# Setup of a convolution and state-space kernel: zero blocks on ScalarE, GpSimd's work put behind the kernel chain, lag products summed by sign on TensorE, tokens queued behind the Toeplitz loads

## The chip, the cores and the metric

One Trainium2 chip, all 8 cores, one batch element of the input on each. The time is device microseconds of the slowest core, from launch to the last instruction. Profiles are of one execution, read on the slowest core (core 4 here), and their times count from the start of that core's span.

## What is computed

```python
B, C, F, T = 8, 64, 161, 400        # H = F = 161 state-space channels, N2 = 32 states
# S4D over the 64 values of c, for each (t, f)
A = -exp(log_A_real) + 1j*A_imag; dtA = A*exp(log_dt)
Cbar = (C_re + 1j*C_im)*(exp(dtA) - 1)/A
K = 2*real(einsum('hn,hnl->hl', Cbar, exp(dtA*arange(L))))        # the kernel: 64 lags per f
y = causal_convolution(u, K) + u*Dskip; y = gelu(y)
y = Wout @ y + bout; y = y[:H]*sigmoid(y[H:])
x = y + x
g = sigmoid(conv1x1(layernorm(x, w0, b0), Wg, bg))
x = conv1x1(x, Wi, bi)
out = conv3x1(layernorm(x*g, w1, b1), Wc, bc)                     # taps over f
```

## The kernel before

Each core takes its 400 time steps as four chunks of 100 tokens. A chunk passes through these stages: S4D as matmuls with a Toeplitz matrix per pair of frequencies (`s4d`, L750), Gelu on ScalarE, the mixing matmuls with GLU and the residual add (`chunk`, 16 steps of four channels, two adds of two channels in each), the first layer norm with gating, the second with the three-tap convolution. Every engine has its own hand-written instruction stream; semaphores join them.

The first chunk has a setup in front of it, and all edits are there.

- **The kernel chain.** VectorE (DVE) builds `dtA`, `Cbar` and two power tables of eight entries each (L977 to L1099) from the state parameters. ScalarE (ACT) helps with Exp, Tanh and Sin (L556 to L561). Six chunks of 7 state-space columns (`KCH`; 28 frequencies each) follow (L1120): two products, a subtraction, one matmul of TensorE with the 0/1 matrix `select` (L743) that sums over 32 states, a copy to `kpad` by ScalarE (L581), the addition of `Dskip` to lag 0 by GpSimd (L472), and a store to the DRAM tensor `kdram` by SyncE (L402).
- **Toeplitz loads.** `toep` is 128 x 81 x 128 f32; each pair of frequencies has two diagonal 64x64 blocks, read from `kdram` with a stride of one element, so in pieces of 64 elements (256 bytes), 10,304 pieces in 14 transfers (L395), `TOEP_PARTS` of 4, 10, 14, 14, 14, 14 and 11 pairs, two transfers each. The off-diagonal blocks must be zero. The first two parts are issued after the third lag chunk's store, the other five after the sixth.
- **GpSimd (POOL).** L445 to L459: clears `kpad`, `toep`, `Rg`, `gates`, `Rw`, `Lsrc`, then makes the late part of the gate weights `G`; L464 the low parts of four weights; L472 the six `Dskip` additions; L476 stores the gate rows to DRAM (`rdram`, 2,016 pieces of 128 bytes by the access pattern) and L484 loads them back as `Rg`.
- **Tokens.** `x1` holds the chunk's 100 tokens, one per partition. For the first chunk they come in two parts: the late frequencies, 73 of 161 (18,688 bytes for each token, 1.87 MB; L385), and the early ones, 88 (22,528 bytes, 2.25 MB; L411), whose place is scratch memory of the setup. Both are one DMA over 100 rows. The token loads of later chunks go as 96 rows and 4 rows (`TOKEN_ROWS`). SyncE's stream is in order: a DMA that waits for a semaphore holds all later ones back. GpSimd's first residual add (L518) waits for both parts and for the first GLU result (L1200).
- `x_first` (L384) and `xring` (L360) are the first chunk's input of S4D.
- `WARM` (L748): ten matmuls without a use of their result.

Of the kernel before, what the change touches and what calls it, by code (L numbers as in the profile page):

```python
# [5 lines left out]
F32 = mybir.dt.float32  # L6
# [96 lines left out]
def conv_seq_program(nc, xc, xt, ssm, packed, w_rest, gate_in, bi_rows, out):  # L103
    ctx = ExitStack()
    with ctx:
# [50 lines left out]
        spare = sb("spare", [P, 1])  # L156
        table_load = sb("table_load", [P, 1])
# [55 lines left out]
        bis = [scratch("x", P) for _ in range(4)]  # L213

# [28 lines left out]
        lags_ready = sem("lags_ready")  # L243
# [94 lines left out]
        def _(sp):  # L338
# [46 lines left out]
            sp.dma_start(x1[0:TK, F_EARLY:F, :], xt[0, :, F_EARLY:F, :]).then_inc(tokens_in, 16)  # L385


            def toeplitz(part):
                q0, q1 = TOEP_PARTS[part]
                sp.wait_ge(lags_stored[q0 // KPAIRS], 16)  # L390
                if part == 0:
                    sp.wait_ge(blocks_cleared, 1)
# [6 lines left out]
            for k in range(NKCH):  # L399
                hs = slice(KCH * k, min(HN, KCH * (k + 1)))  # L400
                sp.wait_ge(lags_ready, k + 1)
# [6 lines left out]

            sp.wait_ge(setup_done, 2)
            sp.wait_ge(gate_rows_stored, 32)  # L410
            sp.dma_start(x1[0:TK, 0:F_EARLY, :], xt[0, :, 0:F_EARLY, :]).then_inc(first_tokens_in, 16)  # L411
# [24 lines left out]
        def _(pool):  # L436
            done = [0]

            def step(ins):
# [5 lines left out]
            step(pool.memset(kpad[0:HQ, :, :], 0.0))  # L445
            step(pool.memset(half[:, :], 0.5))
            pool.memset(toep[:, :, :], 0.0).then_inc(blocks_cleared, 1)
            pool.wait_ge(blocks_cleared, 1)
            pool.memset(Rg[:, :], 0.0).then_inc(blocks_cleared, 1)
            pool.wait_ge(blocks_cleared, 2)  # L450
            step(pool.memset(gates[:, :, :].bitcast(F32), 0.0))
            step(pool.memset(Rw[:, :], 0.0))
            step(pool.memset(Lsrc[:, :], 0.0))
            step(pool.memset(Lsrc[:, WIN + K_ONE:WIN + K_ONE + 3], 1.0))
            pool.wait_ge(weights_in, 16 * 7)

            step(pool.tensor_tensor(G[:, G_LATE:, :], packed_part("WgT").unsqueeze(1).to_broadcast([P, PAIRS - G_LATE, C]),
                                    packed_part("w0c")[:, G_LATE:PAIRS].unsqueeze(2).to_broadcast([P, PAIRS - G_LATE, C]),
                                    ALU.mult))  # L459
# [7 lines left out]

            for k in range(NKCH):
                hs = slice(KCH * k, min(HN, KCH * (k + 1)))
                pool.wait_ge(lags_evacuated, k + 1)  # L470
                k0 = kpad[0:HQ, hs, C - 1]
                pool.tensor_tensor(k0, k0, ssm_in[0:HQ, 5, hs], ALU.add).then_inc(lags_ready, 1)  # L472
# [30 lines left out]
            def chunk(j, tail):  # L503
# [6 lines left out]
                def add(s):  # L510

                    if s == 0:
                        pool.wait_ge(tokens_in, 16 * (2 * TOKEN_PARTS * j + 1))
                        if j == 0:
                            pool.wait_ge(first_tokens_in, 16)
# [871 lines left out]
```

## Time and profile before

| what | value |
|---|---|
| median of 3 runs | 722.83 us (722.48 to 724.43) |
| profiled execution, its own time | 722.09 us |
| its span on the slowest core | 720.0 us |
| spans of the 8 cores | 712.8 to 720.0 us |
| TensorE busy | 617.8 us, 86% |
| VectorE, ScalarE, GpSimd busy | 475.3, 438.1, 430.1 us |

The time is read as the span of the slowest core with about 2 us around it. The busy shares are means over stages: the setup, some 90 us, has TensorE nearly idle, the rest has it nearly full.

### The profile page before, as it was taken

Reading aid. Unit: us, or ns where it says so; the run is one execution under the profiler, and the core shown is the slowest. Engines: PE = TensorE matmul, PEld = TensorE weight load, DVE = VectorE, ACT = ScalarE, POOL = GpSimd, SP = SyncE. Lnnn points to the kernel's source line nnn. Section 1 sums busy time; section 2 is a strip of 40 time slices with the busy share of each in tenths; the row PEclk is TensorE's granted clock in tenths of the full one; section 3 lists DMA queues with packets and bytes.
Section 4 is the critical chain, followed back from the end, with each engine's and each line's share of the span. In section 5 each row is a group of like instructions: output and inputs, shape, how many; then the busy total and the mean of one; then the engine's idle time right before and its main releaser. Section 6 shows DMA issues by size and latency. Waiting matters only on the chain.

```text
span 719.8 us, 13655 instructions; the slowest of 8 cores (712.8 to 720.0 us)
## 1 busy us (share of the span) xinstructions
PE 617.8 (86%) x4744; PEld 591.0 (82%) x4744; DVE 475.3 (66%) x1010; ACT 438.1 (61%) x972; POOL 430.1 (60%) x484
## 2 busy tenths in 40 slices
PE   1067788999969999999969999999879999799698
PEld 1027688899958999999869899999879999789597
DVE  6992256668836567768746567768745577578766
ACT  2024647578846666678746666678746666288543
POOL 9422089936427579846437489746346499556354
PEclk9999989999989999999989999999999999899889
DMA  7719700010037730010047620000067400000023
GB/s 180 210 39 150 188 21 1 1 47 1 1 125 209 207 110 1 13 36 1 1 150 232 184 83 2 24 24 3 1 201 221 147 1 1 2 1 1 1 98 134
DMA packets 36773, 54.92 MB, mean 76 GB/s; under 512 B 15260, under 2 KB 26166, under 8 KB 36250
## 3 DMA queue, kind: packets, MB, share of 16 engines
q1 hardware_dynamic: 36370, 53.55, 26.3%
q8 instruction: 38, 0.62, 0.4%
q0 software_dynamic: 336, 0.51, 0.4%
q14 instruction: 29, 0.24, 0.1%
HBM read 37.11 MB, written 16.93 MB: 75 GB/s over the span
## 4 chain that ended last, share of the span: by engine, by line
PE 66%; DVE 12%; DMA 8%; POOL 6%; issue 3%; SPq 3%; ACT 2%; DVEq 0%; POOLq 0%
PE ps L919 11%; PE ps L845 6%; PE ps L770 5%; PE ps L846 5%; PE ps L847 5%; POOL x L518 5%; PE ps L807 4%; PE ps L812 4%; PE ps L808 4%; PE ps L809 4%; PE ps L830 4%; PE ps L894 4%; DMA x<-in_xt_dram 3%; PE ps L793 3%; PE ps L856 2%
## 5 line engine op out<-in xcount | busy, mean ns | idle before, releaser
L518 POOL TENSOR_TENSOR x<-x,turn 100x322 f32<-100x322 f32 x128 | 159.1, 1265 | 28.1 <-DVE turn L1200 18.5
L498 POOL TENSOR_TENSOR gates<-G,gates 64x256 fp32r<-64x256 f32 x168 | 119.5, 711 | 85.3 <-ACT gates L596 78.5
L544 POOL TENSOR_TENSOR parts<-turn,parts 128x400 fp32r<-128x400 f32 (+1 forms) x84 | 85.6, 1022 | 87.3 <-ACT parts L685 86.2
L1200 DVE TENSOR_TENSOR turn<-ps,turn 100x322 f32<-100x322 f32 x128 | 63.1, 494 | 71.0 <-ACT turn L605 63.9
L845 PE MATMUL ps<-gates,parts 128*100 128x256 f32 x324 | 96.3, 297 | 3.1 <-DVE parts L1218 1.7
L605 ACT ACTIVATE turn<-ps 100x322 f32<-100x322 f32 x128 | 56.2, 440 | 69.6 <-PE ps L812 69.4
L1285 DVE TENSOR_TENSOR turn<-ps,w1c 128x400 f32<-128x400 f32 (+1 forms) x84 | 46.9, 558 | 75.4 <-PE ps L894 74.4
L846 PE MATMUL ps<-gates,parts 128*100 128x256 f32 x324 | 92.0, 284 | 0.0
L847 PE MATMUL ps<-gates,parts 128*100 128x256 f32 x324 | 91.8, 283 | 0.0
L685 ACT ACTIVATE parts<-turn 128x400 fp32r<-128x400 f32 (+1 forms) x84 | 44.1, 526 | 77.3 <-DVE turn L1285 77.1
L770 PE MATMUL ps<-toep,xring 128*100 128x128 f32 x542 | 71.5, 283 | 22.2 <-DMA xring<-in_xc_dram 15.0
L807 PE MATMUL ps<-Wh,parts 128*100 128x322 f32 x256 | 83.9, 328 | 3.1 <-DVE parts L1190 2.3
L770 PEld LDWEIGHTS ps<-toep,xring 128*100 128x100 f32 x542 | 64.7, 174 | 23.6 <-DMA xring<-in_xc_dram 15.6
L812 PE MATMUL ps<-Wr,parts 101*100 101x322 f32 x256 | 80.3, 314 | 0.0
L808 PE MATMUL ps<-Wl,parts 128*100 128x322 f32 x256 | 80.1, 313 | 0.0
L809 PE MATMUL ps<-Wh,parts 128*100 128x322 f32 x256 | 79.9, 312 | 0.0
L919 PE MATMUL ps<-parts,Wself_h 128*128 128x400 f32 x168 | 66.1, 393 | 6.0 <-DVE turn L1298 5.1
L596 ACT ACTIVATE gates<-G 64x256 fp32r<-64x256 f32 x168 | 67.4, 401 | 2.1
L1258 DVE TENSOR_TENSOR x<-ps,turn 100x512 f32<-100x512 f32 (+1 forms) x84 | 56.2, 668 | 17.0 <-ACT turn L654 7.5
L646 ACT ACTIVATE parts<-ps 128x400 fp32r<-128x400 f32 (+1 forms) x84 | 41.0, 494 | 38.2 <-PE ps L830 38.1
L1182 DVE BATCH_NORM_STATS2 stats<-x 100x6 f32<-100x322 f32 x128 | 62.0, 487 | 2.4 <-POOL x L518 2.4
L654 ACT ACTIVATE turn<-ps,rstd 100x512 f32<-100x512 f32 (+1 forms) x84 | 56.0, 671 | 10.2 <-PE ps L858 8.3
(144 smaller groups left out, 1585.7 us busy)
## 6 DMA issues: line engine op xcount, KB each, us to landing
out_dram<-turn SPq DMA_DIRECT2D x80, 200.0 KB, 2.6
x<-in_xt_dram SPq DMA_DIRECT2D x60, 192.0 KB
xring<-in_xc_dram SPq DMA_DIRECT2D x20, 400.0 KB, 5.0
xring<-in_xc_dram SPq DMA_DIRECT2D x7, 600.0 KB, 5.5
x<-in_xt_dram SPq DMA_DIRECT2D x1, 2200.0 KB
x<-in_xt_dram SPq DMA_DIRECT2D x1, 1825.0 KB
toep<-kdram SPq DMA_DIRECT2D x8, 224.0 KB, 7.9
G<-in_xc_dram SPq DMA_DIRECT2D x1, 1400.0 KB, 13.9
```

The lines of the kernel that those rows point to most:

```text
L498: pool.tensor_tensor(gates[r, GL + at:GL + at + n, r], G[r, GP * g:GP * g + n, :], gates[r, GH + at:GH + at + n, r].bitcast(F32), ALU.subt ...
L518: pool.tensor_tensor(dst, dst, glu[s % 2][0:TK].rearrange("p c f -> p f c"), ALU.add).then_inc(residual_added, 1)
L544: pool.tensor_tensor(vl[:, g % VSLOTS, 0:n, :], vw[:, g % 2, 0:n, :], vh[:, g % VSLOTS, 0:n, :].bitcast(F32), ALU.subtract).then_inc(v_low ...
L770: ins = pe.matmul(ps[0:TK, conv_bank(j, g), P * i:P * i + P], x, toep[:, GP * g + i, :], start=True, stop=True)
L807: pe.matmul(o, zh[:, k, l, :], Wh[:, :], start=True, stop=False)
L808: pe.matmul(o, zh[:, k, l, :], Wl[:, :], start=False, stop=False)
L809: pe.matmul(o, zl[:, k, l, :], Wh[:, :], start=False, stop=False)
L812: ins = pe.matmul(o, zrT[0:KR, k, l, :], Wr[:, :], start=False, stop=True)
L845: pe.matmul(o, x1h[:, k % 2, i, :], high, start=(i % 2 == 0), stop=False, skip_group_check=True)
L846: pe.matmul(o, x1h[:, k % 2, i, :], low, start=False, stop=False, skip_group_check=True)
L847: ins = pe.matmul(o, x1l[:, k % 2, i, :], high, start=False, stop=False, skip_group_check=True)
L919: ins = pe.matmul(cols, w[:, :], v.rearrange("p n t -> p (n t)"), start=(m == 0), stop=(m == len(work) - 1), skip_group_check=True)
```

## The change

- ScalarE clears the off-diagonal blocks of `toep` (two instructions of 64 x 81 x 64, one small one) and 24 of the 26 blocks of `gates` with copies of a zero column. It loads a table with a Silu ahead of its wait for the angles.
- GpSimd clears only the parts of `kpad` that no copy writes, then waits until the last of VectorE's twelve products; its other clears, the weight low parts and the late gate weights come behind that. VectorE clears `Rw`.
- VectorE's subtraction is gone: TensorE sums with `select` and with its negative (made by one VectorE instruction) into the same bank, behind a small matmul that puts `Dskip` in lag 0. GpSimd's six additions are gone. SyncE stores a chunk as soon as ScalarE has copied it.
- The `WARM` matmuls stand ahead of the lag sums, after the powers have begun.
- Tokens: both parts are issued on SyncE behind all Toeplitz loads and behind the gate-row stores, which move there from GpSimd, as 96 and 4 rows each. The `Rg` loads follow them on SyncE.

The diff, with declarations left out and lines moved to the left:

```diff
@@ -211,6 +212,7 @@
 bis = [scratch("x", P) for _ in range(4)]
+minus_select = scratch("x", HQ)
@@ -382,14 +388,10 @@
         sp.dma_start(x_first[r][:, 0:n_pairs, :], xc[0, :, q0:q0 + n_pairs, :]).then_inc(first_x_in[r], 16)
-    sp.dma_start(x1[0:TK, F_EARLY:F, :], xt[0, :, F_EARLY:F, :]).then_inc(tokens_in, 16)
...
         sp.wait_ge(lags_stored[q0 // KPAIRS], 16)
-        if part == 0:
-            sp.wait_ge(blocks_cleared, 1)
         for h in range(2):
@@ -398,7 +400,7 @@
         hs = slice(KCH * k, min(HN, KCH * (k + 1)))
-        sp.wait_ge(lags_ready, k + 1)
+        sp.wait_ge(lags_evacuated, k + 1)
         sp.dma_start(kdram.rearrange("(h q) l -> q h l", q=HQ)[:, hs, :], kpad[0:HQ, hs, :]).then_inc(lags_stored[k], 16)
@@ -406,9 +408,26 @@
+    sp.wait_ge(gate_rows_ready, 1)
+    for a, n in ((0, P), (1, FPAD - P)):
+        sp.dma_start(bass.AP(rdram.tensor, a * P * C, [[C, n], [FPAD * C, 2 * NSP], [1, C]]),
+                     tab[0:n, a, :, :]).then_inc(gate_rows_stored, 16)
+    for r0, r1 in zip(TOKEN_ROWS, TOKEN_ROWS[1:]):
+        sp.dma_start(x1[r0:r1, F_EARLY:F, :], xt[0, r0:r1, F_EARLY:F, :]).then_inc(first_tokens_in, 16)
     sp.wait_ge(setup_done, 2)
     sp.wait_ge(gate_rows_stored, 32)
-    sp.dma_start(x1[0:TK, 0:F_EARLY, :], xt[0, :, 0:F_EARLY, :]).then_inc(first_tokens_in, 16)
+    for r0, r1 in zip(TOKEN_ROWS, TOKEN_ROWS[1:]):
+        sp.dma_start(x1[r0:r1, 0:F_EARLY, :], xt[0, r0:r1, 0:F_EARLY, :]).then_inc(first_tokens_in, 16)
+    sp.wait_ge(rank_rows_cleared, 1)
+    for q in range(4):
+        groups = range(q, NG - 1, 4)
+        sp.dma_start(Rg[32 * q:32 * q + 2 * NSP, 0:GP * P * len(groups)].rearrange("p (a w) -> p a w", w=GP * P),
+                     bass.AP(rdram.tensor, q * GP * P, [[FPAD * C, 2 * NSP], [4 * GP * P, len(groups)], [1, GP * P]]))\
+          .then_inc(gate_rows_in, 16)
+    w = P * pairs_of(NG - 1)
+    at = GP * P * ((NG - 1) // 4)
+    sp.dma_start(Rg[0:2 * NSP, at:at + w], bass.AP(rdram.tensor, (NG - 1) * GP * P, [[FPAD * C, 2 * NSP], [1, w]]))\
+      .then_inc(gate_rows_in, 16)
@@ -442,21 +461,10 @@
-    step(pool.memset(kpad[0:HQ, :, :], 0.0))
     step(pool.memset(half[:, :], 0.5))
-    pool.memset(toep[:, :, :], 0.0).then_inc(blocks_cleared, 1)
-    pool.wait_ge(blocks_cleared, 1)
-    pool.memset(Rg[:, :], 0.0).then_inc(blocks_cleared, 1)
-    pool.wait_ge(blocks_cleared, 2)
-    step(pool.memset(gates[:, :, :].bitcast(F32), 0.0))
-    step(pool.memset(Rw[:, :], 0.0))
-    step(pool.memset(Lsrc[:, :], 0.0))
-    step(pool.memset(Lsrc[:, WIN + K_ONE:WIN + K_ONE + 3], 1.0))
-    pool.wait_ge(weights_in, 16 * 7)
...
-    step(pool.tensor_tensor(G[:, G_LATE:, :], packed_part("WgT").unsqueeze(1).to_broadcast([P, PAIRS - G_LATE, C]),
-                            packed_part("w0c")[:, G_LATE:PAIRS].unsqueeze(2).to_broadcast([P, PAIRS - G_LATE, C]),
-                            ALU.mult))
+    step(pool.memset(kpad[0:HQ, :, 0:C - 1], 0.0))
+    step(pool.memset(kpad[0:HQ, :, LAGS - 1:], 0.0))
+    pool.wait_ge(power_products_ready, 2 * NKCH)
@@ -464,30 +472,15 @@
-    for k in range(NKCH):
-        hs = slice(KCH * k, min(HN, KCH * (k + 1)))
-        pool.wait_ge(lags_evacuated, k + 1)
-        k0 = kpad[0:HQ, hs, C - 1]
-        pool.tensor_tensor(k0, k0, ssm_in[0:HQ, 5, hs], ALU.add).then_inc(lags_ready, 1)
...
-    pool.wait_ge(gate_rows_ready, 1)
-    for a, n in ((0, P), (1, FPAD - P)):
-        pool.dma_start(bass.AP(rdram.tensor, a * P * C, [[C, n], [FPAD * C, 2 * NSP], [1, C]]),
-                     tab[0:n, a, :, :]).then_inc(gate_rows_stored, 16)
     pool.memset(rstd[:, :], 0.0).then_inc(setup_done, 1)
+    pool.memset(Rg[:, :], 0.0).then_inc(rank_rows_cleared, 1)
+    step(pool.memset(Lsrc[:, :], 0.0))
+    step(pool.memset(Lsrc[:, WIN + K_ONE:WIN + K_ONE + 3], 1.0))
+    pool.wait_ge(gate_source_in, 32)
+    pool.tensor_tensor(G[:, G_LATE:, :], g_src[:, 0:C].unsqueeze(1).to_broadcast([P, PAIRS - G_LATE, C]),
+                       g_src[:, C + G_LATE:C + PAIRS].unsqueeze(2).to_broadcast([P, PAIRS - G_LATE, C]),
+                       ALU.mult).then_inc(gate_weights_ready, 1)
     pool.wait_ge(setup_done, 2)
-    pool.wait_ge(gate_rows_stored, 32)
-    pool.wait_ge(blocks_cleared, 2)
-    for q in range(4):
-        groups = range(q, NG - 1, 4)
-        pool.dma_start(Rg[32 * q:32 * q + 2 * NSP, 0:GP * P * len(groups)].rearrange("p (a w) -> p a w", w=GP * P),
-                     bass.AP(rdram.tensor, q * GP * P, [[FPAD * C, 2 * NSP], [4 * GP * P, len(groups)], [1, GP * P]]))\
-          .then_inc(gate_rows_in, 16)
-    w = P * pairs_of(NG - 1)
-    at = GP * P * ((NG - 1) // 4)
-    pool.dma_start(Rg[0:2 * NSP, at:at + w], bass.AP(rdram.tensor, (NG - 1) * GP * P, [[FPAD * C, 2 * NSP], [1, w]]))\
-      .then_inc(gate_rows_in, 16)
@@ -510,9 +503,10 @@
             if s == 0:
-                pool.wait_ge(tokens_in, 16 * (2 * TOKEN_PARTS * j + 1))
-                if j == 0:
-                    pool.wait_ge(first_tokens_in, 16)
+                if j:
+                    pool.wait_ge(tokens_in, 16 * 2 * TOKEN_PARTS * j)
+                else:
+                    pool.wait_ge(first_tokens_in, 16 * 4)
             pool.wait_ge(glu_ready, NSUB * j + s + 1)
@@ -555,10 +549,19 @@
     act.activation(eA, ssm_in[:, 0, :], ACT.Exp).then_inc(exps_ready, 1)
+    act.wait_ge(pool_setup_done, 1)
+    act.activation(table_load[:, :], half[:, :], ACT.Silu)
     act.wait_ge(angles_ready, 1)
...
+    act.wait_ge(zero_set, 1)
+    for h in range(2):
+        r, other = slice(C * h, C * h + C), slice(C - C * h, 2 * C - C * h)
+        act.activation(toep[r, :, other], zero[r, :].unsqueeze(2).to_broadcast([C, PAIRS, C]),
+                       ACT.Copy).then_inc(blocks_cleared, 1)
+    act.activation(toep[C:, PAIRS - 1, C:], zero[C:, :].to_broadcast([C, C]), ACT.Copy).then_inc(blocks_cleared, 1)
@@ -567,14 +570,16 @@
-    act.wait_ge(pool_setup_done, 5)
+    act.activation(gates[:, 0:WIH, :], zero[:, :].unsqueeze(2).to_broadcast([P, WIH, P]),
+                   ACT.Copy).then_inc(gate_blocks_cleared, 1)
+    act.wait_ge(gate_blocks_cleared, 1)
     act.wait_ge(weights_in, 16 * 7)
...
-    act.wait_ge(pool_setup_done, 1)
+    act.wait_ge(pool_setup_done, 3)
     for k in range(NKCH):
@@ -709,14 +714,13 @@
-    act.wait_ge(pool_setup_done, 2)
     act.activation(table_load[:, :], half[:, :], ACT.Gelu)
...
     act.wait_ge(setup_done, 2)
-    act.wait_ge(gate_weights_ready, 1)
+    act.wait_ge(gate_weights_ready, 2)
     for j in range(NCHUNK):
@@ -737,15 +741,22 @@
+    pe.wait_ge(powers_begun, 1)
+    for _ in range(WARM):
+        pe.matmul(ps[:, 7, 0:P], ident[:, :], ident[:, :], start=True, stop=True)
+    pe.wait_ge(minus_select_ready, 1)
     for k in range(NKCH):
         n = min(KCH, HN - KCH * k)
-        pe.wait_ge(power_products_ready, k + 1)
-        pe.matmul(ps[0:HQ, 2 + k, 0:C * n], packed_part("select"), prod[k % 2][:, 0, 0:n, :].rearrange("p h l -> p (h l)"),
-                  start=True, stop=True).then_inc(lags_summed, 1)
+        o = ps[0:HQ, 2 + k, 0:C * n]
+        pe.matmul(o.rearrange("p (h l) -> p h l", l=C)[:, :, 0], ident[0:HQ, 0:HQ], ssm_in[0:HQ, 5, KCH * k:KCH * k + n],
+                  start=True, stop=False, skip_group_check=True)
+        for m, signs in enumerate((packed_part("select"), minus_select)):
+            pe.wait_ge(power_products_ready, 2 * k + m + 1)
+            ins = pe.matmul(o, signs, prod[k % 2][:, m, 0:n, :].rearrange("p h l -> p (h l)"),
+                            start=False, stop=(m == 1), skip_group_check=True)
+        ins.then_inc(lags_summed, 1)
     pe.wait_ge(lags_evacuated, NKCH)
...
-    for _ in range(WARM):
-        pe.matmul(ps[:, 7, 0:P], ident[:, :], ident[:, :], start=True, stop=True)
+    pe.wait_ge(blocks_cleared, 3)
@@ -966,6 +977,7 @@
+    dve.memset(zero[:, :], 0.0).then_inc(zero_set, 1)
     dve.memset(ms[:, :], 0.0).then_inc(out_evacuated, PRESET)
@@ -1088,6 +1100,9 @@
+    dve.memset(spare[:, :], 0.0).then_inc(powers_begun, 1)
+    dve.wait_ge(weights_in, 16 * 7)
+    dve.tensor_scalar(minus_select, packed_part("select"), -1.0, None, mul).then_inc(minus_select_ready, 1)
     for s in (1, 2, 4):
@@ -1123,11 +1138,10 @@
         for m, (a, b) in enumerate(((Ar, Br), (Ai, Bi))):
-            count(dve.tensor_tensor(prod[k % 2][:, m, 0:n, :].rearrange("p h (i j) -> p h i j", i=LI),
-                                    a[:, hs, :].unsqueeze(3).to_broadcast([P, n, LI, LI]),
-                                    b[:, hs, :].unsqueeze(2).to_broadcast([P, n, LI, LI]), mul))
-        settle()
-        dve.tensor_tensor(prod[k % 2][:, 0, 0:n, :], prod[k % 2][:, 0, 0:n, :], prod[k % 2][:, 1, 0:n, :], sub).then_inc(power_products_ready, 1)
+            dve.tensor_tensor(prod[k % 2][:, m, 0:n, :].rearrange("p h (i j) -> p h i j", i=LI),
+                              a[:, hs, :].unsqueeze(3).to_broadcast([P, n, LI, LI]),
+                              b[:, hs, :].unsqueeze(2).to_broadcast([P, n, LI, LI]),
+                              mul).then_inc(power_products_ready, 1)
     dve.wait_ge(conv_offset_ready, 1)
@@ -1158,7 +1172,8 @@
     settle()
-    dve.wait_ge(pool_setup_done, 4)
+    count(dve.memset(Rw[:, :], 0.0))
+    settle()
     for n in range(GP):
@@ -1170,7 +1185,7 @@
                       g_src[:, C:C + G_LATE].unsqueeze(2).to_broadcast([P, G_LATE, C]), mul).then_inc(gate_weights_ready, 1)
-    dve.wait_ge(gate_weights_ready, 1)
+    dve.wait_ge(gate_weights_ready, 2)
     dve.wait_ge(s4d_done, NG)
```

## Rows read from the trace of the kernel before

**Rows 1.** The page, part 4: the whole chain that ended last, by line.

```profile
PE ps L919 11%; PE ps L845 6%; PE ps L770 5%; PE ps L846 5%; PE ps L847 5%; POOL x L518 5%; PE ps L807 4%; PE ps L812 4%; PE ps L808 4%; PE ps L809 4%; PE ps L830 4%; PE ps L894 4%; DMA x<-in_xt_dram 3%; PE ps L856 2%; SPq L395 2%
```

**Rows 2.** Chain of waits, 36 to 92 us: start us, us, what.

```profile
51.21 0.58 SPq L395
...
69.33 21.47 DMA x<-in_xt_dram
...
90.92 1.26 POOL x L518
```

**Rows 3.** Timeline of SyncE's queue: start us, us, engine line op.

```profile
9.68 0.42 SPq L385 DMA_DIRECT2D x<-in_xt_dram  x1
43.30 3.81 SPq L402 DMA_DIRECT2D kdram<-z  x3
47.23 2.67 SPq L395 DMA_DIRECT2D toep<-kdram  x4
...
51.21 18.03 SPq L395 DMA_DIRECT2D toep<-kdram  x10
```

**Rows 4.** Chain of waits, 2 to 39 us, same columns.

```profile
4.00 1.29 DVE z L963 x2
...
6.24 7.98 DVE z L996
...
14.50 1.28 ACT L560
...
17.08 2.47 DVE z L963
...
20.52 4.39 DVE z L960 x3
...
25.13 0.76 DVE z L960
...
38.48 0.63 DVE z L1126
```

**Rows 5.** Timeline of GpSimd (POOL), first 60 us.

```profile
0.74 4.46 POOL L445 MEMSET z<- 4x5248 f32 x1 [0.29 <-POOLq L1373]
...
5.43 8.75 POOL L447 MEMSET toep<- 128x10368 f32 x1
...
16.62 2.88 POOL L451 MEMSET gates<- 128x3328 f32 x1
...
20.66 4.19 POOL L457 TENSOR_TENSOR G<-x 128x2368 f32<-128x2368 f32 x1
```

**Rows 6.** Timeline of TensorE (PE), 39 to 52 us: the lag sums.

```profile
40.36 3.39 PE L743 MATMUL ps<-z,x 128*4 128x448 f32 x4 [23.98 <-DVE z L1130]
43.93 2.84 PE L743 MATMUL ps<-z,x 128*4 128x448 f32 x4 [0.18 <-DVE z L1130]
47.50 0.91 PE L743 MATMUL ps<-z,x 128*4 128x448 f32 x2 [0.73 <-DVE z L1130]
```

**Rows 7.** Four stretches: busy us by engine, PEclk, DMA share, GB/s.

```profile
10.00:20.00 10.00, 2.77 (x12) 2.28 (x12) 8.48 (x13) 2.31 (x8) 9.83 (x4) 1.00 1.01 298
24.00:31.00 7.00, 0.00 (x0) 0.00 (x0) 6.83 (x34) 0.00 (x0) 3.14 (x6) 1.00 0.61 155
76.00:82.00 6.00, 6.00 (x38) 6.00 (x38) 0.00 (x0) 2.57 (x5) 0.00 (x0) 0.65 0.94 204
84.00:90.00 6.00, 4.62 (x39) 4.24 (x37) 1.68 (x4) 5.52 (x17) 1.38 (x3) 1.00 0.57 167
```

**Rows 8.** Groups of ScalarE (ACT) to 75 us: busy us, mean ns.

```profile
L573 ACT ACTIVATE Wh<-x 128x322 fp32r<-128x322 f32 x1 | 0.5, 473 | 3.9 <-POOL Lsrc L453 3.9
...
L573 ACT ACTIVATE gates<-x 128x128 fp32r<-128x128 f32 x1 | 0.3, 293 | 0.0
```

**Rows 9.** Timeline, 74.5 to 91 us, of VectorE (DVE).

```profile
89.47 0.89 DVE L1200 TENSOR_TENSOR turn<-ps,turn 100x322 f32<-100x322 f32 x2 [2.05 <-ACT turn L605]
```

**Rows 10.** Timeline of TensorE, 70 to 84 us.

```profile
74.58 8.44 PE L770 MATMUL ps<-toep,turn 128*100 128x128 f32 x50 [3.21 <-DMA toep<-kdram]
```

More of the change, by code:

```diff
@@ L156, in conv_seq_program @@
         spare = sb("spare", [P, 1])
+        zero = sb("zero", [P, 1])
         table_load = sb("table_load", [P, 1])
@@ L242, in conv_seq_program @@
         lags_evacuated = sem("lags_evacuated")
-        lags_ready = sem("lags_ready")
+        zero_set = sem("zero_set")
+        powers_begun = sem("powers_begun")
+        minus_select_ready = sem("minus_select_ready")
+        gate_blocks_cleared = sem("gate_blocks_cleared")
+        rank_rows_cleared = sem("rank_rows_cleared")
         vector_setup_done = sem("vector_setup_done")
```

## The prediction, made before the changed kernel ran

> **What bounds the kernel now.** I read the page's chain first. It ends in TensorE's work of the four chunks [rows 1], of which no edit touches anything, so what counts is how much earlier the first chunk can start. Then I followed the chain of waits backwards from the first residual add. That add began at 90.92 us and was released by the landing of the early tokens, issued at 69.33, 21.47 us before [rows 2]. The tokens were issued so late because SyncE's queue is in order: ten Toeplitz issues stood ahead of them for 18 us from 51.21 [rows 3]. These waited for the sixth lag chunk, the lags for VectorE's powers. The other input of the add, the GLU result, was ready at 89.47 + 0.45 = 89.9 [rows 9], so two paths end within 1 us of each other here: Toeplitz, S4D, mixing on the one side, Toeplitz queue and tokens on the other. An edit must shorten both. Behind this add the first chunk runs at the pace of GpSimd and TensorE, and nothing in it changes: an add that starts x us earlier ends the kernel x us earlier.
>
> **VectorE's chain, 3.6 to 38.5 us.** Rows 4 show single instructions on 128x41 elements of 8, 2.5, 4.4 us, where others of the size took 0.1 to 0.2. Each lies under a GpSimd instruction [rows 5]: `kpad`'s memset to 5.2, `toep`'s to 14.18, `gates`' to 19.50, the multiplication for `G` to 24.85. VectorE's instruction ends within 0.1 us of GpSimd's. All these go. What is freed, per row of [rows 4], at 0.1 us for one instruction: 1.29 to 0.2 (1.1), 7.98 to 0.1 (7.9), 2.47 to 0.1 (2.4), 4.39 to 0.35 for three (4.0), 0.76 and the two copies behind it (1.5), and some 0.6 under the smaller memsets. The table load of 1.28 moves ahead of ScalarE's wait for the angles: ScalarE idled there, but VectorE has about 1 us of own work beside Tanh and Sin, so I count 1.2. Sum 18.7. If the Silu table did not hold Tanh and Sin, the load would come back in its place: 1.3 us the other way at most. The first product starts at 38.48 - 18.7 = 19.8.
>
> The Trainium skill, "SBUF — State Buffer", section "Who interferes with whom", has GpSimd and a VectorE instruction in a two-port mode exclude each other for a whole instruction, and two SBUF inputs only against a GpSimd instruction that reads. The trace agrees: the 4.4 us one is a product of two inputs under the multiplication for `G`. By the same rule GpSimd's work, now behind the last product, stalls VectorE's table casts there; those have 10 us and more to spare before SyncE asks for them.
>
> **ScalarE's new clears.** The nearest rows give 473 ns for 322 elements and 293 for 128 [rows 8], so 0.93 ns an element and 0.17 fixed. One block clear of 5,184 elements costs 5.0 us, two 10.0; `gates`' 3,072 elements 3.0. With the copies that stood there (about 2.6) ScalarE is busy from 6 to about 22 us. It is wanted first at 22, for the first lag chunk. If it were 2 us late, the third chunk, on which the Toeplitz loads wait, would still be in time. So I count nothing; without that cover it is the excess itself, bound 0 to 3.
>
> **Lag sums.** Before, a chunk cost VectorE 1.16 + 0.63 = 1.79. Now VectorE needs 1.16 and TensorE two matmuls. What one costs depends on TensorE's state: the first three took about 1.7 us each (two in 3.39, with the next begun at 43.93), the fifth 0.91 [rows 6], of 448 columns in both cases. I take 0.82 a matmul and 0.1 for the small one, 1.75 a chunk, since the ten warm-up matmuls and the setup matmuls now run just before. First matmul at 20.6, six chunks to 31.0, copy 0.5, store 0.4: the burst of Toeplitz issues starts at 31.9 instead of 51.21, 19.3 earlier. The other bound: all sums at 1.7, 3.5 a chunk, 10 us later.
>
> **Toeplitz burst.** 8,512 pieces took from 51.21 to about 74.5, when the last part but one had landed for TensorE [rows 10]: 23.3 us, 2.7 ns a piece. In it GpSimd's gate-row stores and loads were in flight as well. The first two parts, undisturbed, had their 1,792 pieces issued in 2.67 us [rows 3], 1.5 ns each, but issuing is not landing. Alone, the burst should take between 14 (somewhat above that issue pace) and 23.3; I take 18, saving 5.3. The end of S4D then comes at about 53, the GLU result six us later at 59, well ahead of the tokens.
>
> **Gate-row stores** now stand between Toeplitz and tokens: 2,016 pieces. Below: nothing, as they are few bytes. Above: at 2.7 ns each, 5.5. I take 3.0.
>
> **Tokens.** This is the edit that speaks against the change: the late 1.87 MB were loaded in idle time and are now on the path. In 24 to 31 us they were alone and had a DMA share of 0.61 at 155 GB/s; 84 to 90, mostly early tokens, 0.57 at 167; with input loads beside them 204 at 0.94; the input loads alone 298 at 1.01 [rows 7]. A share near 10 of 16 engines with 100 rows says that ten engines carry such a load; 96 rows may use all. The sum: 4.12 MB at 250 GB/s, between 204 and 298, 16.5 us, and 2.6 for the engines that carry one of the four remaining rows (41 KB at 15.6 GB/s) besides: 19.1, where the early part before needed 90.8 - 74.5 = 16.3. Cost 2.8; bounds -0.8 (14.0 + 1.5) and 6.5 (20.2 + 2.6).
>
> The Trainium skill, "DMA: Bandwidth & Descriptors", section "Why a DMA increments its semaphore by 16 and not by 1", gives 10 engines for 100 partitions and 16 for 96; rows 7 agree. By it 4.12 MB at ten engines' 167 GB/s would have been 24.7 us.
>
> **Sum.** -19.3 - 5.3 + 3.0 + 2.8 = -18.8: first add at 72.1. The profiled execution's own 722.09 becomes 703.3; the median of the runs is 0.74 above it, so 704.0. The `Rg` loads and the next chunk's input, queued behind the tokens, are wanted only after the mixing stage, 50 us on. SyncE's wait for the stored gate rows falls in the flight of the late tokens. What is late next are the tokens themselves; TensorE waits some 8 us with its buffers full, which may cost 1 to 3 us in a slow restart, against a head start of about as much. I count zero.
>
> **Rivals.**
> - *Fast queue* (0.15). Burst 14, gate rows 1, tokens -0.8: -19.3 - 9.3 + 1 - 0.8 = -28.4, 694.4. For it: the issue pace and 298 GB/s in rows 3 and 7. Against: no token load reached that.
> - *Slow queue* (0.12). The burst isn't held up by GpSimd's transfers but by its own small pieces, 23.3 again, gate rows 5.5, tokens 6.5: -7.3, 715.5. For it: 204 GB/s with all engines busy.
> - *TensorE slow in the lag sums* (0.06). +10: 714. For it: the three slow sums at 40 to 45; it idles some 1.5 us between warm-up and first product. Against: ten matmuls stand right ahead.
> - *Tokens back on the path, the other sign* (0.04). If the four loads went no faster than the early load did from issue to landing, 2.25 MB in 21.47, 105 GB/s, 4.12 MB would take 39.3 us from about 53, the add starts at 92.3 and the kernel is 1.4 slower, 724. It turns slower below 4.12 MB / 37.9 us = 109 GB/s. Against: that load shared its queue with the end of the burst and the next input.
> - *The clears stall nothing, GpSimd's memsets are not what held VectorE* (0.02): then only the table load, the subtraction and the burst are gained, and the extra tokens cost as said: 3 to 5 us, 719.
>
> **How the numbers follow.** The forecast has 0.60, within 699 to 709 (burst 15 to 21, gate rows 1 to 5, restart up to 3). The remaining 0.01 is for what I don't see. The range of eight in ten, 695 to 713, takes the forecast, the nearer half of the two queue cases, and leaves the cold sums and the other sign out. A measurement of this kernel tells about 0.3%, 2.2 us, from no change. Faster than that: all but the other sign and part of the unseen, 0.95; within 0.02; slower 0.03.
>
> **What would show it.** In the profile after: no VectorE instruction over 0.5 us before the products; the first product at 19 to 21; one table load before Tanh and none before Sin; two lag matmuls at 0.8 each; the burst from about 32 to 50; DMA share near 1.0 during the tokens; the first add at 70 to 75 and released by the tokens, not by VectorE. The prediction fails if the add is released by the GLU result, or starts after 80, or if the mixing stage after it grows by more than 3 us.

## The result and the profile after

The changed kernel takes 712.52 us (median of 4 runs, 711.77 to 713.96); the kernel before took 723.55 in the same comparison (4 runs, 722.48 to 724.43). The ratio is 0.9851, interval 0.9826 to 0.9875: 1.5% faster, 11 us, where 18.8 were predicted. The profiled execution took 713.96 us, its slowest core is core 5 with a span of 712.1; the cores' spans are 704.1 to 712.1, before 712.8 to 720.0. Averaged over the eight cores, the first residual add begins at 79.1 us (77.3 to 81.6), before at 88.9 (87.0 to 90.9): 9.8 earlier, so nearly all of the gain is there, as the prediction had it. In the experiments one run each of `e5`, `e6` and `e10` fell in a slower state of the chip, in which cores show a lower granted clock, and is left out of the medians.

The page's chain after, by line. Against [rows 1] the loads of Toeplitz blocks have left the list and the tokens stand higher:

```profile
PE ps L930 10%; PE ps L856 6%; PE ps L857 5%; PE ps L858 5%; PE ps L781 5%; PE ps L818 5%; PE ps L823 4%; PE ps L819 4%; PE ps L820 4%; PE ps L841 4%; POOL x L512 4%; DMA x<-in_xt_dram 4%; PE ps L905 3%; PE ps L867 3%; PE ps L804 3%
```

The chain of waits, 0 to 100 us, core 5 (start us, us, what). It answers to [rows 2] and [rows 4]:

```profile
4.31 0.28 DVE z L974 x2
...
12.94 1.62 DVE z L971 x9
...
20.88 0.64 DVE z L1141
21.56 1.67 PE ps L755 x4
...
32.45 0.58 SPq L397
...
46.71 1.39 SPq L413
48.15 5.15 DMA rdram<-x
53.38 0.32 SPq L420
53.74 26.68 DMA x<-in_xt_dram
80.49 2.48 POOL x L512 x2
```

No instruction of VectorE on the chain is long any more: the 1.62 us are nine instructions together. The first product starts at 20.88 instead of 38.48, the first of the ten Toeplitz issues at 32.45 instead of 51.21, the early tokens are issued at 53.74 instead of 69.33. But they land only after 26.68 us, where before 21.47 were enough [rows 2], and with the late part, which was loaded in idle time before.

SyncE's queue in the timeline, same stretch as [rows 3] and further:

```profile
23.88 3.62 SPq L404 DMA_DIRECT2D kdram<-z  x3
27.55 2.62 SPq L397 DMA_DIRECT2D toep<-kdram  x4
...
32.45 14.22 SPq L397 DMA_DIRECT2D toep<-kdram  x10
46.71 4.00 SPq L413 DMA_DIRECT2D rdram<-x  x2
50.76 1.22 SPq L416 DMA_DIRECT2D x<-in_xt_dram  x2
53.38 0.90 SPq L420 DMA_DIRECT2D x<-in_xt_dram  x2
54.32 1.92 SPq L424 DMA_DIRECT2D Rg<-rdram  x4
56.28 0.46 SPq L429 DMA_DIRECT2D Rg<-rdram  x1
56.78 2.25 SPq L366 DMA_DIRECT2D xring<-in_xc_dram  x3
```

The last three lines matter: eight transfers are issued within 5 us behind the early tokens, by a queue that doesn't wait for them. The stretches in which the tokens are in flight (columns as in [rows 7]):

```profile
54.00:60.00 6.00, 4.34 (x40) 3.94 (x39) 1.42 (x3) 4.38 (x11) 0.89 (x2) 1.00 0.96 246
60.00:64.00 4.00, 4.00 (x24) 4.00 (x23) 0.95 (x2) 3.69 (x9) 0.49 (x2) 0.60 1.14 145
64.00:70.00 6.00, 4.28 (x33) 4.07 (x31) 1.48 (x3) 3.08 (x9) 0.00 (x0) 0.98 0.93 204
70.00:78.00 8.00, 0.00 (x0) 0.00 (x0) 0.00 (x0) 0.00 (x0) 0.00 (x0) 0.57 0.94 139
```

The DMA share is near 1 throughout, as predicted, but only the first 6 us run near the 250 GB/s of the sum. Then come 145, 204 and 139, and part of these bytes belongs to the transfers behind.

TensorE (timeline) and the GLU result of VectorE (`turn`, then the add waits for tokens):

```profile
15.83 4.39 PE L746 MATMUL ps<-ident 128*128 128x128 f32 x20
...
21.56 1.67 PE L755 MATMUL ps<-z,x 128*4 128x448 f32 x4 [1.22 <-DVE z L1141]
...
60.72 0.49 PE L818 MATMUL ps<-Wh,parts 128*100 128x322 f32 x1
61.01 0.47 PE L819 MATMUL ps<-Wl,parts 128*100 128x322 f32 x1
```

```profile
64.24 0.49 DVE L1215 TENSOR_TENSOR turn<-ps,turn 100x322 f32<-100x322 f32 x1 [2.05 <-ACT turn L610]
```

GpSimd's wait in the list of waits, 50 to 84 us (us in total, times, longest):

```profile
POOL x L512 <- DMA x<-in_xt_dram: 18.7, 1, 18.7
```

The GLU result is there at 64.24 + 0.49 = 64.7, where it came at 89.9 before [rows 9]; the add stands still until 80.49. The two paths that ended together before now end 16 us apart, and all of that is tokens. ScalarE's clears (timeline; two blocks of `toep`, then `gates`) cost no wait:

```profile
6.16 9.05 ACT L562 ACTIVATE toep<-zero 64x5184 f32<-64x5184 f32 x2
...
15.94 2.76 ACT L573 ACTIVATE gates<-zero 128x3072 fp32r<-128x3072 f32 x1
```

### The profile page after: what moved, and what is told of

Same layout as the page of the kernel before. It is cut to its first block, busy times and chain, and to the rows that moved or that the text cites. A ratio compares the mean times of both kernels' runs of the same rounds, so it can differ in the third digit from the quotient of the medians.

```text
span 712.1 us, 13698 instructions; the slowest of 8 cores (704.1 to 712.1 us)
## 1 busy us (share of the span) xinstructions
PE 624.9 (88%) x4768; PEld 597.4 (84%) x4768; DVE 463.2 (65%) x1008; ACT 450.5 (63%) x977; POOL 408.8 (57%) x469
## 4 chain that ended last, share of the span: by engine, by line
PE 68%; DMA 9%; DVE 8%; POOL 6%; issue 3%; SPq 3%; ACT 2%; DVEq 0%; POOLq 0%
PE ps L930 10%; PE ps L856 6%; PE ps L857 5%; PE ps L858 5%; PE ps L781 5%; PE ps L818 5%; PE ps L823 4%; PE ps L819 4%; PE ps L820 4%; PE ps L841 4%; POOL x L512 4%; DMA x<-in_xt_dram 4%; PE ps L905 3%; PE ps L867 3%; PE ps L804 3%
## 5 line engine op out<-in xcount | busy, mean ns | idle before, releaser
L491 POOL TENSOR_TENSOR gates<-G,gates 64x256 fp32r<-64x256 f32 x168 | 119.6, 712 | 84.9 <-ACT gates L601 77.9
L538 POOL TENSOR_TENSOR parts<-turn,parts 128x400 fp32r<-128x400 f32 (+1 forms) x84 | 85.7, 1023 | 86.5 <-ACT parts L690 85.3
L1300 DVE TENSOR_TENSOR turn<-ps,w1c 128x400 f32<-128x400 f32 (+1 forms) x84 | 46.9, 558 | 74.5 <-PE ps L905 71.2
L690 ACT ACTIVATE parts<-turn 128x400 fp32r<-128x400 f32 (+1 forms) x84 | 44.1, 525 | 76.6 <-DVE turn L1300 76.4
L818 PE MATMUL ps<-Wh,parts 128*100 128x322 f32 x256 | 85.3, 333 | 2.5 <-DVE parts L1205 2.5
L781 PEld LDWEIGHTS ps<-toep,xring 128*100 128x100 f32 x542 | 65.0, 175 | 25.9 <-DMA xring<-in_xc_dram 15.2
L823 PE MATMUL ps<-Wr,parts 101*100 101x322 f32 x256 | 81.3, 318 | 0.0
L820 PE MATMUL ps<-Wh,parts 128*100 128x322 f32 x256 | 81.0, 317 | 0.0
## 6 DMA issues: line engine op xcount, KB each, us to landing
G<-in_xc_dram SPq DMA_DIRECT2D x1, 1400.0 KB, 14.1
```

The source lines that it names most:

```text
L491: pool.tensor_tensor(gates[r, GL + at:GL + at + n, r], G[r, GP * g:GP * g + n, :], gates[r, GH + at:GH + at + n, r].bitcast(F32), ALU.subt ...
L538: pool.tensor_tensor(vl[:, g % VSLOTS, 0:n, :], vw[:, g % 2, 0:n, :], vh[:, g % VSLOTS, 0:n, :].bitcast(F32), ALU.subtract).then_inc(v_low ...
L781: ins = pe.matmul(ps[0:TK, conv_bank(j, g), P * i:P * i + P], x, toep[:, GP * g + i, :], start=True, stop=True)
L818: pe.matmul(o, zh[:, k, l, :], Wh[:, :], start=True, stop=False)
L820: pe.matmul(o, zl[:, k, l, :], Wh[:, :], start=False, stop=False)
L823: ins = pe.matmul(o, zrT[0:KR, k, l, :], Wr[:, :], start=False, stop=True)
```

## The experiments

Each is the changed kernel with the edit shown, except `e10`, which is the kernel before with one part of the change. "First add" is the start of the first residual add, as mean over the eight cores of the profile; the changed kernel has 79.1. Ratios are against the kernel before, on the same chip and in the same comparison; `e1` to `e4`, `e5` to `e8` and `e9` to `e12` are three such comparisons on three chips. Times of different comparisons are set side by side below, and a difference of 1 or 2 us between them is weaker evidence than the first adds.

**e1: late tokens ahead of the Toeplitz loads.**

```diff
+    for r0, r1 in zip(TOKEN_ROWS, TOKEN_ROWS[1:]):          # late part, after the x_first loads
+        sp.dma_start(x1[r0:r1, F_EARLY:F, :], ...).then_inc(first_tokens_in, 16)
     def toeplitz(part):
...
-    (the same two lines behind the gate-row stores)
```

> The late tokens (1.87 MB, 96 and 4 rows) are issued again ahead of the lag stores, behind the first inputs; all else is the changed kernel. Theory 1 (the bytes of the late tokens on the path are the cost, 4.12 MB at the 153 GB/s seen): only 2.25 MB stand behind the gate rows, 14.7 us instead of 27; the lag stores wait some 2.5 us behind the late tokens in the rings; first add at about 71 instead of 80.5, kernel 702 to 705. Theory 2 (the tokens are slowed by what is issued behind them, Rg and the next input): the slow end of 5 us stays, first add 73 to 76. Theory 3 (the late tokens delay the Toeplitz loads by as much as they take, 7 to 12 us): no gain over the changed kernel, 711 to 714.

Measured: 708.37 us, ratio 0.9808 (0.9789 to 0.9827). First add 75.9, 3.2 earlier than the changed kernel. Chain of waits, core 7:

```profile
25.58 10.91 DMA kdram<-z
36.51 0.68 SPq L400
...
61.72 15.29 DMA x<-in_xt_dram
```

The early tokens alone need 15.3 us instead of 26.7, a gain of 11. But the first lag chunks' store, issued at 25.58 behind the late tokens in the same queue, lands 10.91 us later, so the Toeplitz loads start at 36.51 (27.55 in the changed kernel) and the early tokens are issued at 61.72 (53.74). Eight of the eleven are given back.

**e2: the tokens with nothing behind them.**

```diff
+    sp.wait_ge(first_tokens_in, 16 * 4)
     sp.wait_ge(rank_rows_cleared, 1)       # Rg loads and next input follow
```

> One wait is added: SyncE issues the Rg loads and the next input only when the first chunk's tokens have landed. Theory 2 (their transfers slow the end of the tokens): tokens land 3 to 6 us earlier, first add 75 to 77, kernel 707 to 709. Theory 1 (plain bytes): first add stays at 79 to 81, kernel 712 to 713. The Rg loads and the next input are wanted 50 us later, so their delay costs nothing in either.

Measured: 708.38 us, ratio 0.9810 (0.9785 to 0.9835). First add 75.5. Chain of waits and stretches, core 0:

```profile
52.80 23.62 DMA x<-in_xt_dram
```

```profile
54.00:60.00 6.00, 4.34 (x41) 3.94 (x40) 1.41 (x3) 4.12 (x12) 0.90 (x2) 1.00 0.95 228
60.00:63.00 3.00, 3.00 (x26) 2.99 (x25) 0.62 (x2) 2.98 (x8) 0.48 (x1) 1.00 1.23 166
...
67.00:70.00 3.00, 0.50 (x5) 0.31 (x3) 0.00 (x0) 0.85 (x2) 0.00 (x0) 1.00 0.97 218
70.00:76.00 6.00, 0.00 (x0) 0.00 (x0) 0.00 (x0) 0.00 (x0) 0.00 (x0) 0.59 0.26 60
```

A wait added to the kernel makes it faster: the transfers behind the tokens cost 3.6 us at the first add. What remains is 23.6 us (24.0 from the end of the gate rows) and not 19.1, and the last line shows where: from 70 on few engines are at work (share 0.26) and 60 GB/s come in, six microseconds for 0.36 MB. A slow stretch at 60 to 63 is there without foreign transfers as well, but not on every core: cores 0 and 4 have 166 and 160 GB/s, cores 2 and 6 have 236 and 228.

**e3: each part of the tokens as one DMA over 100 rows.**

```diff
-    for r0, r1 in zip(TOKEN_ROWS, TOKEN_ROWS[1:]): ...       # both parts
+    sp.dma_start(x1[0:TK, F_EARLY:F, :], xt[0, :, F_EARLY:F, :]).then_inc(first_tokens_in, 16)
+    sp.dma_start(x1[0:TK, 0:F_EARLY, :], xt[0, :, 0:F_EARLY, :]).then_inc(first_tokens_in, 16)
```

> The tokens of the first chunk go again as one DMA of 100 rows for the late and one for the early part, in the new place. If 96 rows use 16 engines and the rate follows the engines (the prediction's step): 4.12 MB at the 167 GB/s of ten engines is 24.7 us where the split should have taken 19, so 5 us or more slower than the changed kernel, 718. If the rate is set elsewhere, as 27 us for the split loads suggest: within 2 us of the changed kernel, 711 to 714; if the two loads of four rows are themselves the slow end: faster by 1 to 3 us, 710.

Measured: 714.68 us, ratio 0.9900 (0.9877 to 0.9923), first add 80.4, 1.3 us behind the changed kernel's, the time 2.2. Core 1, chain and last stretch:

```profile
54.43 28.34 DMA x<-in_xt_dram
```

```profile
70.00:80.00 10.00, 0.00 (x0) 0.00 (x0) 0.00 (x0) 0.00 (x0) 0.00 (x0) 0.58 0.60 171
```

With a share of 0.60 the load still moves 171 GB/s. Dividing the rows in 96 and 4 occupies all engines, but each then carries less: in its last stretch the changed kernel moves 139 GB/s at a share of 0.94. Over the whole load the split gains a little. On the mean of the cores, issue of the early part to landing takes 27.7 us here and 25.6 in the changed kernel; the split is worth about 2 us, not the 5 and more that engine counts would give. The Trainium skill, "DMA: Bandwidth & Descriptors", section "Why a DMA increments its semaphore by 16 and not by 1", gives 10 engines for 100 rows and 16 for 96. The shares of 0.60 here and near 1 in the changed kernel agree with the counts; the rates don't follow them.

**e4: `toep` cleared by GpSimd again**, at the head of its stream, all else as changed.

```diff
+    pool.memset(toep[:, :, :], 0.0).then_inc(blocks_cleared, 1)
+    pool.wait_ge(blocks_cleared, 1)
     step(pool.memset(kpad[0:HQ, :, 0:C - 1], 0.0))
...
-    act.activation(toep[r, :, other], zero[r, :]..., ACT.Copy)      # three clears
```

> One part is undone: GpSimd clears the whole of toep at the start (8.75 us) as before, and ScalarE's clears of it are left out. Port theory: VectorE's tensor_scalar at 4.3 us waits until GpSimd's memset ends at about 9.7, one instruction of 5 us or more in VectorE's chain, first product at 26 instead of 20.9, every later step and the first add 5.3 us later, kernel 717 to 719. Rival (VectorE's long instructions had another cause): no instruction over 0.5 us, first product at 21, kernel 712 to 713.

Measured: 719.82 us, ratio 0.9968 (0.9948 to 0.9989), first add 86.5, 7.4 later. GpSimd's and VectorE's timelines, core 5:

```profile
0.89 8.74 POOL L467 MEMSET toep<- 128x10368 f32 x1
9.69 2.24 POOL L469 MEMSET z<- 4x2583 f32 x1
```

```profile
3.67 8.30 DVE L973 TENSOR_SCALAR z<-z 128x41 f32<-128x41 f32 x3
12.01 0.67 DVE L976 SCALAR_TENSOR_TENSOR z<-z 128x41 f32<-128x41 f32 x3
```

Three instructions that need 0.1 to 0.2 us each take 8.30. In the chain of waits two of them end at 9.70, with the memset of `toep`, the third at 11.98, with the one of `kpad`, which now comes late enough to meet VectorE. The three of `SCALAR_TENSOR_TENSOR` behind take 0.67. This one clear, with what it pushes behind it, costs 7.4 us at the first add, 2 more than was expected from the memset of `toep` alone. It is what the Trainium skill, "SBUF — State Buffer", section "Who interferes with whom", says of a VectorE instruction in a two-port mode, which `tensor_scalar` can enter: it is blocked for a whole instruction of GpSimd. The trace agrees.

**e5: the warm-up matmuls back behind the lag sums** (the three lines of `WARM` moved behind `blocks_cleared`).

```diff
-    for _ in range(WARM):                                    # ahead of the lag sums
     ...
     pe.wait_ge(blocks_cleared, 3)
+    for _ in range(WARM):
```

> The ten warm-up matmuls go back behind the lag sums; all else is the changed kernel. If they bring TensorE to speed for the sums: the first two chunks (four matmuls of 448 columns) take 1.6 each instead of 0.8, the third is mixed, so the lag stage ends 3 to 4 us later and the warm-up's own 2.4 us follow it unseen by the loads; burst of Toeplitz issues at 35.5 to 36.5 instead of 32.45, kernel 715 to 717. Rival (TensorE is at speed from the setup matmuls alone): burst at 32.5, kernel 712 to 713.

Measured: 714.04 us, ratio 0.9891 (0.9874 to 0.9907), first add 81.3. TensorE's timeline, core 2:

```profile
21.51 3.15 PE L753 MATMUL ps<-z,x 128*4 128x448 f32 x4 [4.88 <-DVE z L1141]
...
24.71 2.77 PE L753 MATMUL ps<-z,x 128*4 128x448 f32 x4
```

Only the first two chunks are slow, 2.6 us in sum (on two of the eight cores only the first); the rest take 1.67 as with the warm-up ahead. On the mean of the cores the ten Toeplitz issues start at 34.5 instead of 32.5. So the warm-up's place is worth about 2 us, less than was expected of this run, and the bound of 10 in the prediction was far too wide: even without it only two of six chunks are slow.

**e6: VectorE's subtraction back**, one matmul a chunk.

```diff
-    for m, signs in enumerate((packed_part("select"), minus_select)): ...   # two matmuls
+    pe.matmul(o, packed_part("select"), prod[k % 2][:, 0, 0:n, :]..., start=False, stop=True).then_inc(lags_summed, 1)
...
+    dve.tensor_tensor(prod[k % 2][:, 0, 0:n, :], prod[k % 2][:, 0, 0:n, :], prod[k % 2][:, 1, 0:n, :], sub)
```

> The subtraction is VectorE's again, one matmul a chunk; Dskip still comes by the small matmul, all else is the changed kernel. Sums by rows: VectorE 1.79 a chunk against TensorE's 1.72, so the sixth store comes 0.4 to 1 us later: 712 to 714, and signs on TensorE are worth less than 1 us. Rival (the sign sums carry a good part of the gain, 2 us or more): 715 or above. Third way: TensorE, with gaps in it again, runs the sums slowly (1.6 each) but stays below VectorE's pace: no difference.

Measured: 712.76 us, ratio 0.9871 (0.9854 to 0.9887), first add 79.0. On the mean of the cores the ten Toeplitz issues start at 33.0 instead of 32.5, and the time is that of the changed kernel. The sum by signs is worth half a microsecond at the burst and nothing that these runs can tell at the end.

**e7: the last four rows spread over the engines**, with e2's wait.

```diff
-    96 and 4 rows
+    sp.dma_start(x1[0:96, ...], ...)
+    for r in range(96, TK):     # each row written as [1, 16, n / 16]
+        sp.dma_start(x1[r:r + 1, ...].rearrange("p (a b) -> p a b", a=16), ...)
```

> As the experiment in which the tokens land before the Rg loads are issued, and besides each of the last four token rows goes as a DMA of its own in 16 pieces, so that no four engines have a seventh row. If those four rows make the slow end (from about 70 us on only a few engines were busy): issue of the early tokens to the last landing falls from 21.7 to 23.6 us by 2 to 4, first add at 71 to 74, kernel 704 to 706. Rival (the end is a slow engine whatever the rows, or a single row goes by one engine): no change against 708.4 or up to 2 us slower, for six more issues of 0.4 us.

Measured: 708.98 us, ratio 0.9822 (0.9807 to 0.9837), first add 76.3: no gain over e2. Stretch of 70 to 75, core 4:

```profile
70.00:75.00 5.00, 0.00 (x0) 0.00 (x0) 0.00 (x0) 0.00 (x0) 0.00 (x0) 0.50 0.07 27
```

The trace's packets are still one of 22,528 bytes for each row: the 16 pieces lie behind one another in memory and went as one. A share of 0.07 is one engine of 16: from 70 us on, rows follow one another and one engine is at work. The edit didn't spread the rows, so this run can't tell whether spreading them helps.

**e8: e1 and e7 together.** The edit is the sum of the two.

> Late tokens issued ahead of the lag stores, in even rows, the early ones in even rows, and both landed before the Rg loads are issued. If the slow end of the late tokens made the first lag store land at 36.5 us with 96 and 4 rows: it now lands at 30 to 32, the burst starts at 34.5 to 36, early tokens take 11 to 13 us after their issue at 56 to 57, first add at 68 to 70, kernel 700 to 703. If the lag store waits as long as before (36): burst at 40, first add 73 to 75, 705 to 708.

Measured: 710.06 us, ratio 0.9843 (0.9827 to 0.9859), first add 76.5. In the chain of waits of core 1 the store of the lags takes 15.39 us from 23.26, behind the late tokens with their serial rows, against 10.91 in e1. The early load is the shortest of all, 12.34 us, and issued latest of the changed kernel's variants, at 65.70.

**e9: gate rows stored and loaded from GpSimd's queue again.** Both blocks are moved from SyncE's stream to GpSimd's, with GpSimd waiting for the stores.

```diff
-    sp.wait_ge(gate_rows_ready, 1); sp.dma_start(... rdram ...)       # and the five Rg loads
+    pool.wait_ge(gate_rows_ready, 1); pool.dma_start(... rdram ...)
```

> The gate-row stores and the Rg loads go back to GpSimd's queue, as before the change; all else is the changed kernel. Prediction's steps: the stores' 3 us on SyncE's path go (tokens are issued at once behind the burst), but GpSimd's transfers are in flight during the burst, which then takes up to 5 us longer (18.3 to 23). Together 711 to 716. If GpSimd's transfers never slowed the burst (the slow-queue rival): burst still 18 us, tokens 3 to 5 us earlier, 707 to 709.

Measured: 713.05 us, ratio 0.9844 (0.9796 to 0.9892), first add 78.3. SyncE's queue and chain of waits, core 5:

```profile
32.70 15.22 SPq L397 DMA_DIRECT2D toep<-kdram  x10
```

```profile
47.97 1.40 SPq L412
50.26 28.87 DMA x<-in_xt_dram
```

The early tokens are issued at 50.26 instead of 53.74 and take 28.87 us instead of 26.68 beside the gate rows. The time is the changed kernel's (712.5, and 711.6 in `e12`). This run also prices what GpSimd's transfers do to the Toeplitz burst: its ten issues take 15.0 us on the mean of the cores, 14.1 in the changed kernel and 16.2 before, so their absence is worth about 1 us of issue time, not 5.

**e10: the kernel before, with only the tokens moved**: both parts behind the Toeplitz loads, 96 and 4 rows, as in the change's diff.

> The kernel before, with one part of the change alone: the late tokens issued behind the Toeplitz loads, both parts as 96 and 4 rows. Theory from the profiles (4.12 MB need 24 to 27 us behind the burst instead of 21.5 from issue): first add 4 to 7 us later, 727 to 730, so this part alone makes the kernel slower and the gain comes from the setup chain. Rival (the split in rows pays for the extra bytes, as predicted with 2.8 us): 724 to 726. Third: no difference, 722.

Measured: 731.01 us, ratio 1.0096 (1.0067 to 1.0124): slower. First add 96.6, 7.6 later than before. Chain of waits and last stretch, core 3:

```profile
70.94 27.62 DMA x<-in_xt_dram
```

```profile
90.00:98.00 8.00, 0.00 (x0) 0.00 (x0) 0.00 (x0) 0.00 (x0) 0.00 (x0) 0.54 0.96 195
```

This is the token term of the prediction measured by itself: 7.6 us, predicted 2.8, and above the 4 to 7 expected of this run.

**e11: the four rows spread again**, each as two DMAs of every other piece, so that none can be joined; with e2's wait.

> Tokens alone in the queue as in the earlier experiments; each of the last four rows goes as two DMAs of 16 pieces with gaps between them (every other piece of 584 or 704 bytes), so that they can't be joined to one piece on one engine. If the last four rows are the slow end (in the experiment before, the 96 rows had ended at 70 us and single pieces of 22,528 bytes followed one by one to 77): landing at 71 to 73, first add 72 to 74, kernel 703 to 706. If only few engines are used again: 708 to 711.

Measured: 710.02 us, ratio 0.9792 (0.9757 to 0.9826), first add 76.4. SyncE's timeline and a stretch, core 3:

```profile
51.20 6.02 SPq L418 DMA_DIRECT2D x<-in_xt_dram  x8
...
57.88 6.33 SPq L426 DMA_DIRECT2D x<-in_xt_dram  x8
```

```profile
70.00:75.00 5.00, 0.00 (x0) 0.00 (x0) 0.00 (x0) 0.00 (x0) 0.00 (x0) 0.71 0.52 99
```

The tail now has 99 GB/s instead of 27, but eight small issues hold the queue for 6 us, twice, so the early 96 rows are issued at 57.34, in e7 at 53.37. The spread gains about as much as the issues cost: the first add is at 76.4, in e7 at 76.3. That is far from the 72 to 74 expected.

**e12: the changed kernel again**, beside e9 to e11.

> The changed kernel itself, unaltered, on the same chip as the three others, to compare them directly: 711 to 714.

Measured: 711.60 us (710.61 to 712.86), ratio 0.9816 (0.9782 to 0.9851), first add 78.9. The ratio's interval overlaps that of e2 (0.9810), so the ratios can't tell the two kernels apart; the profiles do: first adds 77.9 to 79.7 on the eight cores here, 73.6 to 76.7 in e2.

The shortest medians are those of e1 and e2, both at 708.4: 3 to 4 us less than the changed kernel (711.6 and 712.5), 2% less than the one before. e11, with e2's wait, has 710.0 and the lowest ratio, 0.9792, and the intervals overlap, so no order among the three is shown. A kernel that loads the late tokens early but lets the lag store pass was not tried.

## Why the prediction was right in its direction and too large in its size

The time lies in the wide range of 695 to 713, by half a microsecond, and outside the forecast of 699 to 709 that had most of the chances. One of the prediction's own signs of failure came about: the first add starts at 80.49 on the slowest core, after 80 (79.1 on the mean of the cores). The mechanism of the gain is as described; the step that failed is the token term.

- **VectorE's chain: right.** 18.7 us were to go, the first product to start at 19.8; it started at 20.88, 17.6 earlier. e4 shows the mechanism: put the memset of `toep` back and 8 us return to three instructions. The other long instructions went together with GpSimd's work beside them and were not put back one by one. One table load stands ahead of Tanh and Sin, as said.
- **Clears hidden: right.** 9.05 and 2.76 us, predicted 10.0 and 3.0, and ScalarE waits 2.96 us for the first lag sum afterwards. Nothing waits for it.
- **Lag sums: right.** 1.72 us a chunk, predicted 1.75; the burst starts at 32.45, predicted 31.9.
- **Burst and gate rows: right in length, the saving not shown.** Predicted 18 + 3.0 = 21 from the first issue; in the trace 53.30 - 32.45 = 20.9. But the 5.3 saved were counted from a burst of 23.3, read on the slowest core, whose ten issues took 18.03 us; the mean of the cores is 16.2. On that mean the burst starts 18.5 us earlier (50.99 to 32.50) and the add only 9.8, so 8.6 are given back after the start of the burst, where the sum had 0.5 (-5.3 + 3.0 + 2.8). e10 puts 7.6 of them on the tokens. The remaining edits behind the burst's start add 1.0, where the sum had them save 2.3.
- **Tokens: wrong, and this is the step that failed.** Predicted 19.1 us from the end of the gate rows, measured 80.42 - 53.30 = 27.1, so 8.0 more. On this core it is, with the 0.5 us that the burst started late, the whole difference between 72.1 and 80.49. Over the eight cores, with e10 as the measure, the tokens are 4.8 of the 9.0 us that the forecast has too much, burst and gate rows 3.3, the start of the burst 0.8. Which share of it is called tokens depends on where the burst is said to end, as both are in flight together; either way the token term is the largest. The cost of this edit was said to be 2.8, with an upper bound of 6.5; e10 has 7.6 at the first add, above the bound. The 8.0 of this core have three parts. First, "The `Rg` loads and the next chunk's input, queued behind the tokens, are wanted only after the mixing stage" is true, but asks only who waits for them. They are issued within 5 us and share the engines: 27.1 us here, 24.0 in e2's profile (52.37 to 76.42), so 3.1, and 3.6 in the mean of the first adds. Second, the rate: e2 brings in all but the last 0.36 of 4.12 MB in 17.6 us, 214 GB/s and not 250, 2.6 us more. Third, the end: these 0.36 MB take 6.4 us, where the sum had 1.4 at full rate and 2.6 for the rows, 2.4 more. Together 8.1 for a difference of 8.0. Of the three only the first is shown by an experiment. e7 was to take the third away and left the rows on one engine; e11 shortened it and put another cost in its place. Whether the rows' tail can be taken away at a profit is open, and so is why the rate falls at 60 to 63 us on some cores.
- **GLU result at 59: wrong, without effect.** It came at 64.7. S4D ended near 57.5, not 53, and the mixing matmuls started 0.27 us apart (the 0.47 of the lines is the length of one, which overlaps the next) with a granted clock of 0.60 in that stretch, the lower level of 1.2 GHz for most of it. The tokens hide it, and in e2 still: there it is ready at 64.4 and the add begins at 76.49.
- **Restart counted zero: right in sum.** TensorE stood still for 15.2 us and then started its first 15 mixing matmuls 0.27 us apart instead of 0.15, 1.8 us. On average over the cores the add began 9.8 us earlier and the median spans are 9.6 and 9.7 shorter (717.1 and 717.6 to 707.5 and 707.9), so little of it is left at the end.
- **Rivals.** Three rivals lie nearer to the measured time than the forecast's 704: TensorE slow (714), slow queue (715.5) and "the clears stall nothing" (719). TensorE slow is near by chance: the six chunks were not slow in the trace, and e5 gives 2 us without the warm-up, not 10. Slow queue is right in its half on the tokens (+6.5); its 23.3 + 5.5 = 28.8 us of burst and gate rows were 20.9. "Tokens back on the path" pointed at the right term, with 109 GB/s as the point of turning; the trace has 4.12 MB / 27.1 us = 152. "The clears stall nothing" was refuted by e4.

## What to carry to other kernels

When a transfer comes onto the path, price everything that the same queue issues within its flight, whoever wants it and however late: a queue that doesn't wait shares the engines out. A load that was free in idle time is not cheap beside others; here moving 1.87 MB from an idle stretch cost 7.6 of the 17.4 us that the rest had gained (9.8 + 7.6), and one added wait brought about half of it back at the first add (3.6). When a saving is counted from the length of a stage, read that length on all cores: 18.0 us on the slowest was 16.2 on the mean. And when two paths end together, say after the edit which is longer and by how much: here 16 us of slack say that nothing but the tokens is worth more work in this stage.

## What the runs showed of the hardware

- In the last stretch of the tokens ten engines of 16 carried 171 GB/s (share 0.60, e3), all of them 139 (share 0.94, the changed kernel) or 195 (share 0.96, e10, where the `Rg` loads are not behind the tokens). More engines at work did not carry more in proportion.
- A row split into contiguous pieces by its description alone went as one packet through one engine (e7: share 0.07, 27 GB/s); with gaps between the pieces it spread (e11: 0.52, 99 GB/s), at 0.75 to 0.79 us of SyncE's queue for each issue.
- A small store behind a large load in one queue landed 10.9 us after its issue (e1), 15.4 behind the load with serial rows (e8).
- TensorE's first lag sums without warm-up took 3.15 and 2.77 us a chunk, the next ones 1.67 (e5), while the granted clock in the profile's rows was 1.00 from 21 to 32 us: the pace of a matmul shows more than that column. With ten warm-up matmuls ahead all took 1.67 on seven of the changed kernel's eight cores, but core 6 still had 3.13 for the first chunk, and three cores of e1 had 3.15.
